# Layered graph network on one core: VectorE's last row groups without a loop, and another order of the first loads

**Profiler page.** One profiled execution on the slowest core, in us unless ns is written; L12 is line 12 of the kernel. 1 busy time (PEld: TensorE's weight loads), 2 busy tenths in 40 slices (PEclk: granted clock), 3 DMA queues, 4 the chain that ended last, 5 costly groups with the idle time before them and its releaser, 6 DMA issues.

```text
span 1150.7 us, 42492 instructions
## 1 busy us (share of the span) xinstructions
PE 1066.2 (93%) x16477; PEld 668.4 (58%) x16477; DVE 930.1 (81%) x1555; ACT 653.5 (57%) x1680; POOL 71.6 (6%) x131
## 2 busy tenths in 40 slices
PE   6599999999999976998999999999879899999995
PEld 4365666666666654655666666666456565555553
DVE  5998999999999964876878778787479767677676
ACT  1577687787878753322332323323257678788684
POOL 1400000000000000100110101101111100000000
PEclk9899999999999988999999999999989999999998
DMA  8999999999999505787889898988560396444301
GB/s 239 299 353 306 352 362 358 362 363 355 365 357 366 183 12 158 233 270 247 267 282 302 277 305 275 297 288 259 110 120 2 72 217 125 93 92 91 69 1 23
DMA packets 267025, 261.92 MB, mean 228 GB/s; under 512 B 26284, under 2 KB 266964, under 8 KB 266964
## 3 DMA queue, kind: packets, MB, share of 16 engines
q1 hardware_dynamic: 266964, 261.16, 74.7%
HBM read 232.28 MB, written 27.53 MB: 226 GB/s over the span
## 4 chain that ended last, share of the span: by engine, by line
PE 60%; DVE 28%; issue 6%; ACT 3%; SPq 1%; DMA 1%; DVEq 0%; POOL 0%; ACTq 0%; POOLq 0%
PE ps L471 17%; DVE at L978 16%; PE ps L513 15%; PE ps L659 8%; PE ps L691 7%; PE ps L693 7%; DVE hT L986 7%; PE ps L526 4%; PE ps L450 1%; DMA nat<-in_adj 1%; ACT work L736 1%; SPq L281 1%; PE ps L464 1%; PE ps L497 1%; DVE tv L1002 1%
## 5 line engine op out<-in xcount | busy, mean ns | idle before, releaser
L978 DVE STREAM_TRANSPOSE at<-nat 128x1024 f32<-128x1024 f32 x390 | 447.7, 1209 | 25.0 <-PE ps L526 24.7
L471 PE MATMUL ps<-nat,ez 128*64 128x256 f32 x3200 | 368.2, 389 | 17.9 <-ACT ps L755 8.0
L471 PEld LDWEIGHTS ps<-nat,ez 128*64 128x64 f32 x3200 | 234.6, 140 | 138.6 <-issue 26.7
L513 PE MATMUL ps<-at,tv 32*64 32x512 f32 x1280 | 301.2, 598 | 0.0
L513 PE MATMUL ps<-at,xT 32*64 32x512 f32 x3840 | 298.9, 598 | 0.0
L883 ACT ACTIVATE at<-ps 128x512 int16<-128x512 f32 (+1 forms) x480 | 218.4, 530 | 67.9 <-PE ps L693 67.6
L1234 DVE CAST wr<-at 128x512 fp32r<-128x512 bf16 (+1 forms) x480 | 173.6, 398 | 67.8 <-ACT at L883 51.3
L777 ACT ACTIVATE work<-at 128x1280 bf16<-128x1280 f32 x154 | 193.3, 1256 | 0.5
L513 PEld LDWEIGHTS ps<-at,xT 32*64 32x64 f32 x3840 | 123.7, 133 | 103.9 <-issue 102.9
L766 ACT ACTIVATE xT<-tv 32x128 f32<-32x128 f32 x480 | 147.5, 307 | 37.2 <-DVE tv L1108 31.6
L659 PE MATMUL ps<-wr,s 128*128 128x512 f32 (+1 forms) x480 | 133.7, 387 | 3.3 <-DVE wr L1234 3.3
(11 more groups left out here) (129 smaller groups left out, 698.5 us busy)
## 6 DMA issues: line engine op xcount, KB each, us to landing
nat<-in_adj SPq DMA_DIRECT2D x390, 512.0 KB, 6.8
mask_t<-hT SPq DMA_DIRECT2D x80, 320.0 KB, 6.3
nat<-mask_t SPq DMA_DIRECT2D x64, 320.0 KB, 6.7
at<-mask_t SPq DMA_DIRECT2D x16, 320.0 KB, 10.5
xa<-in_x SPq DMA_DIRECT2D x5, 256.0 KB, 3.7
ez<-xb SPq DMA_DIRECT2D x16, 80.0 KB, 2.2
out_x<-xa SPq DMA_DIRECT2D x16, 80.0 KB, 2.0
W<-in_L_gnn_W_u SPq DMA_DIRECT2D x2, 16.0 KB, 2.3
```

Source lines behind the costliest of these rows:

```text
L471: return mm(tacc[h * F:(h + 1) * F, 0:PW], ez[:, k, :], nat[:, k, :], start=opens, stop=(k >= K - 2), skip_group_check=True)
L513: last = mm(hacc[h * F:(h + 1) * F, q * BANK:(q + 1) * BANK], x_of_quadrant(par_, q, x, j), cols[:, h, :, :], start=(first and c == 0), st ...
L978: V.transpose(quad[par_][:, :, GK * grp:GK * (grp + 1), :].rearrange("p c k a -> p k c a"), nat[:, GK * grp:GK * (grp + 1), :].rearrange(" ...
```

**Starting point.**

- time, median of 3 runs (lowest to highest): 1147.77 us (1144.22 to 1152.26)
- the profiled execution: its own time, its span: 1152.41 us, 1150.7 us
- busy share of the span: PE, DVE, ACT, POOL: 93%, 81%, 57%, 6%
- granted clock of TensorE, mean: 0.969
- last load of panel 0 (the chain of waits: DMA `nat<-in_adj` 10.20 us from 18.51): landed at 28.71 us
- first mask of the first pass starts, last one starts no later than: 32.73 us, 397.2 us
- PE busy, DVE busy, data rate from 48 to 370 us: 313.87 and 309.64 of 322 us, 352 GB/s
- a panel of the first pass in the steady part (L978 at 309.25 and 327.29 us in the chain): 18.0 us

**Reference program.**

```python
# x: 5120 x 64 float32, adj: 5120 x 5120 float32 (0.3% of it not zero)
def _L0(x): u = p0 * p1 * (diag[:, None] * x @ W) + x       # one W, diag, par for rows < 2048, another above
            h = adj @ (adj.T @ u)
            return layernorm(h) * gamma + beta + x
def _L1(x): z = dinv[:, None] * (x @ W); return relu(dinv[:, None] * (adj.T @ z + z) + b)   # dinv from adj's column sums
def _L2(x): Ax = adj @ x; return 1 - 0.1 * x - 0.01 * sum(x * Ax, axis=1)
def _L3(x): rank = cumsum(adj != 0, axis=1)                 # the last 100 neighbours of each row,
            w = mask * where(pos > 0, 0.5 ** (k - pos), 0)  # each worth half of the next
            return w @ (x @ weight) + bias
for layer in (_L0, _L1, _L2, _L3): x = layernorm(x + layer(x))
```

**Modification.** VectorE's loop over the row groups 1 to 3 becomes a Python loop, so that its instructions are written out; the other engines keep theirs. SyncE issues the five loads of x first and then the first panel. The small early loads and `beta` go to ScalarE's queue. GpSimd makes the identity first, with a semaphore of its own, and makes `2 x + beta` in five pieces, each once its piece of x has landed. VectorE's five pieces of layer 0's operand (`make_e`) are mixed with the first turns of panel 0.

```diff
@@ sync
-            load_x(0)
-            sp.wait_ge(made_zero, 1)
-            load_weight(0, W_u, in_Wu)
-            load_x(1)
-            sp.dma_start(dg[0:KU, :], ...)      # and dg[KU:K], par twice
-            load_x(2)
-            load_weight(1, W_i, in_Wi)
-            for b in range(3, NB):
+            for b in range(NB):
                 load_x(b)
...
             for grp in range(NG):
                 load(0, grp)
-            for i, v in enumerate((gamma, beta, b1, b3)):
+            for i, v in ((0, gamma), (2, b1), (3, b3)):
@@ gpsimd
+            pool.wait_ge(in_beta, 16)
             for b in range(NB):
+                blk = slice(b * KB, (b + 1) * KB)
                 pool.wait_ge(in_x[b], 16)
-            pool.wait_ge(in_late, 16 * 8)
-            pool.tensor_scalar(xb[:, :, :], xa[:, :, :], 2.0, None, ALU.mult).then_inc(u_ready, 1)
-            pool.wait_ge(u_ready, 1)
-            pool.tensor_tensor(xb[:, :, :], xb[:, :, :], ...beta over K..., ALU.add).then_inc(u_ready, 1)
+                pool.tensor_scalar(xb[:, blk, :], xa[:, blk, :], 2.0, None, ALU.mult).then_inc(u_ready, 1)
+                pool.wait_ge(u_ready, 2 * b + 1)
+                pool.tensor_tensor(xb[:, blk, :], xb[:, blk, :], ...beta over KB..., ALU.add).then_inc(u_ready, 1)
+            pool.wait_ge(in_late, 16 * 7)
@@ scalar
-            act.wait_ge(consts, 12)
+            act.wait_ge(made_zero, 1)
+            for w, semaphore, i in ((W_u, in_Wu, 0), (W_i, in_Wi, 1)):
+                for h in range(2):
+                    act.dma_start(W2[...], w).then_inc(semaphore, 16)
+                if i == 0:
+                    ...                          # dg twice, par twice
+            act.dma_start(rows[:, 1, :], beta...).then_inc(in_beta, 16)
+            act.wait_ge(ident_ready, 2)
@@ vector
+                if isinstance(p, int) and p == 0:
+                    for b in range(NB):
+                        make_e(b)
+                        if b >= 2:
+                            turn_quads(0, p, par_, range(b - 2, b - 1))
+                    turn_quads(0, p, par_, range(NB - 2, TAKE))
+                else:
+                    turn_quads(0, p, par_, range(TAKE))
...
             row_group(0, True)
-            before = done[0]
-            with dve.Fori(1, Q) as r:
-                done[0] = before + (r - 1) * FINISH_LINKS
+            for r in range(1, Q):
                 row_group(r, False)
-            done[0] = before + (Q - 1) * FINISH_LINKS
```

More of the change, by code:

```diff
@@ L140, in resnorm_kernel @@
         in_late = sem("in_late")
+        in_beta = sem("in_beta")
+        ident_ready = sem("ident_ready")
         made_zero = sem("made_zero")
@@ L297, in _ @@
                 load(0, grp)
-            for i, v in enumerate((gamma, beta, b1, b3)):
+            for i, v in ((0, gamma), (2, b1), (3, b3)):
                 sp.dma_start(rows[:, i, :], v.rearrange("(a n) -> a n", a=1).broadcast_to([P, F])).then_inc(in_late, 16)
+            sp.wait_ge(made_zero, 1)
             for i, w in enumerate((W1, W3)):
@@ L355, in _ @@
             pool.memset(W2[:, :, :], 0.0).then_inc(made_zero, 1)
-            pool.memset(ident[:, :], 0.0).then_inc(consts, 1)
+            pool.memset(ident[:, :], 0.0).then_inc(ident_ready, 1)
+            pool.wait_ge(ident_ready, 1)
+            pool.affine_select(out=ident[:, :], in_=ident[:, :], compare_op=ALU.not_equal, fill=1.0,
+                               base=0, pattern=[[-1, P]], channel_multiplier=1).then_inc(ident_ready, 1)
             pool.memset(center[:, :], -1.0 / F).then_inc(consts, 1)
@@ L359, in _ @@
             pool.memset(rest[:, :], -STEP).then_inc(consts, 1)
-            pool.wait_ge(consts, 4)
-            pool.affine_select(out=ident[:, :], in_=ident[:, :], compare_op=ALU.not_equal, fill=1.0,
-                               base=0, pattern=[[-1, P]], channel_multiplier=1).then_inc(consts, 1)
+            pool.wait_ge(consts, 3)
             pool.affine_select(out=upto[:, :], in_=upto[:, :], compare_op=ALU.is_ge, fill=0.0,
@@ L369, in _ @@
                                base=0, pattern=[[1, P]], channel_multiplier=-1).then_inc(consts, 1)
-            pool.wait_ge(consts, 7)
+            pool.wait_ge(consts, 5)
             pool.memset(center[0:F, F:P], 0.0).then_inc(consts, 1)
             pool.memset(center[F:P, 0:F], 0.0).then_inc(consts, 1)
-            pool.wait_ge(consts, 9)
+            pool.wait_ge(consts, 7)
             pool.affine_select(out=center[:, :], in_=center[:, :], compare_op=ALU.not_equal, fill=1.0 - 1.0 / F,
@@ L381, in _ @@
                                base=0, pattern=[[-1, P]], channel_multiplier=1).then_inc(consts, 1)
+            pool.wait_ge(in_beta, 16)
             for b in range(NB):
+                blk = slice(b * KB, (b + 1) * KB)
                 pool.wait_ge(in_x[b], 16)
-            pool.wait_ge(in_late, 16 * 8)
-            pool.tensor_scalar(xb[:, :, :], xa[:, :, :], 2.0, None, ALU.mult).then_inc(u_ready, 1)
-            pool.wait_ge(u_ready, 1)
-            pool.tensor_tensor(xb[:, :, :], xb[:, :, :],
-                               rows[:, 1, :].rearrange("p (a f) -> p a f", a=1).broadcast_to([P, K, F]),
-                               ALU.add).then_inc(u_ready, 1)
+                pool.tensor_scalar(xb[:, blk, :], xa[:, blk, :], 2.0, None, ALU.mult).then_inc(u_ready, 1)
+                pool.wait_ge(u_ready, 2 * b + 1)
+                pool.tensor_tensor(xb[:, blk, :], xb[:, blk, :],
+                                   rows[:, 1, :].rearrange("p (a f) -> p a f", a=1).broadcast_to([P, KB, F]),
+                                   ALU.add).then_inc(u_ready, 1)
+            pool.wait_ge(in_late, 16 * 7)
             pool.wait_ge(v_ready[0], NB)
@@ L602, in turn_group @@
                 if s == 0 and i == 0:
+                    pe.wait_ge(consts, 10)
                     pe.wait_ge(centerg_ready, 1)
@@ L620, in turn_group @@
                     last.then_inc(hg_back, 1)
-            pe.wait_ge(consts, 12)
+            pe.wait_ge(ident_ready, 2)
             turn_x(0, 0, 0, xa, bank_of(0))
@@ L646, in _ @@
                     first_group(1, 0, grp, True)
-                pe.wait_ge(in_late, 16 * 8)
+                pe.wait_ge(in_late, 16 * 7)
                 project_x(1, b, norm_bank(b), 2)
@@ L808, in main_out @@
                     ins.then_inc(hT_ready[s], 2)
-            act.wait_ge(consts, 12)
+            act.wait_ge(made_zero, 1)
+            for w, semaphore, i in ((W_u, in_Wu, 0), (W_i, in_Wi, 1)):
+                for h in range(2):
+                    act.dma_start(W2[h * F:(h + 1) * F, i, h * F:(h + 1) * F], w).then_inc(semaphore, 16)
+                if i == 0:
+                    act.dma_start(dg[0:KU, :], diag_u.rearrange("(k p) -> k p", p=P)).then_inc(in_factors, 16)
+                    act.dma_start(dg[KU:K, :], diag_i.rearrange("(k p) -> k p", p=P)).then_inc(in_factors, 16)
+                    for n, v in enumerate((par_u, par_i)):
+                        act.dma_start(par[:, 2 * n:2 * n + 2],
+                                      v.rearrange("(a n) -> a n", a=1).broadcast_to([P, 2])).then_inc(in_factors, 16)
+            act.dma_start(rows[:, 1, :], beta.rearrange("(a n) -> a n", a=1).broadcast_to([P, F])).then_inc(in_beta, 16)
+            act.wait_ge(ident_ready, 2)
             for b in range(NB):
@@ L945, in _ @@
             dve.wait_ge(in_factors, 16 * 4)
+            dve.wait_ge(made_zero, 1)
             link(V.tensor_tensor(sm[:, 6, 0:1], par[:, 0:1], par[:, 1:2], ALU.mult))
@@ L956, in bank, with make_e @@
                 return hacc[:, b * BANK:(b + 1) * BANK].rearrange("p (n f) -> p n f", n=KB)
-            for b in range(NB):
+            def make_e(b):
                 dve.wait_ge(xw_done[0], b + 1)
@@ L993, in first_panel @@
                     dve.wait_ge(deg_done, (p - 1) * C)
-                turn_quads(0, p, par_, range(TAKE))
+                if isinstance(p, int) and p == 0:
[6 more added lines that the diff above has]
+                    turn_quads(0, p, par_, range(TAKE))
                 take(0, p)
@@ L1007, in _ @@
             first_panel(0, 0)
-            dve.wait_ge(consts, 12)
+            dve.wait_ge(consts, 10)
             V.tensor_reduce(same_b, ident[:, :].rearrange("p (q b) -> p b q", q=Q), AX_X, ALU.add).then_inc(same_b_ready, 1)
             first_panel(1, 1)
-            dve.wait_ge(in_late, 16 * 8)
+            dve.wait_ge(in_late, 16 * 7)
             V.tensor_tensor(centerg[:, :].rearrange("p (n f) -> p n f", n=2), center[:, :].rearrange("p (n f) -> p n f", n=2),
@@ L1062, in make_z @@
                                 ALU.mult).then_inc(v_ready[1], 1)
-            dve.wait_ge(u_ready, 2)
+            dve.wait_ge(u_ready, 2 * NB)
             for t in range(NB + 2):
@@ L1224, in finish @@
                     dve.wait_ge(y_ready, r * NC + (NC if whole else c + 1))
-            FINISH_LINKS = NC * (1 + 2 + 1 + 1 + 1 + 4)
             def row_group(r, first):
```

**Estimate beforehand.** VectorE and TensorE together were taken to bound the first pass, TensorE the row groups. 12 us (start) + 4.4 (loop turns) + 0.6 (clock) = 17 us, so 1147.8 - 17 = 1131 us; range 1122 to 1142 us.

**After the run.** New time over old: 0.9871, so faster.

| | before | changed | ratio (95% interval) |
|---|---|---|---|
| time, median (lowest to highest), 4 runs each | 1146.88 us (1144.22 to 1152.26) | 1132.14 us (1129.17 to 1136.49) | 0.9871 (0.9828 to 0.9915) |
| the same two, timed again | 1148.08 us (7 runs) | 1131.76 us (4 runs) | 0.9858 (0.983 to 0.9886) |
| span of the profiled execution, granted clock | 1150.7 us, 0.969 | 1127.5 us, 0.979 | |

The change is worth 14.8 us by the first pair (0.0129 x 1146.88) and 16.3 us by the second. The two profiles stand 23.2 us apart, but the changed one is the fastest execution of its four and the other, at 1152.41 us, is slower than all four of this table; so the spans are not to be subtracted, only stretches of them.

What follows compares the result with a forecast made beforehand.

Steps and rivals of the forecast that it cites:

- 9.1 us on this: Start, VectorE's masks of panel 0: GpSimd's two operations on xb cost VectorE about 9.1 us, all counted as gained.
- the step that VectorE and TensorE, and not the loads, set the pace of the first pass: First pass: VectorE and TensorE limit it together, without VectorE waiting for loads, so the start's 12 us reach its end.
- 4.4 us for the two stalls: End, both loop turns: VectorE idles 2.72 and 2.87 us, needs about 0.5 us written out; 4.4 us come back.
- the clock term: End, after the second stall: perhaps 1 us of lower clock comes back, entered in the sum as 0.6 us.
- The term that missed: Start, first panel's loads: issued about 4.5 us earlier, of which 3 us were counted as gained.
- this delay: Start: GpSimd's pieces hold VectorE's operand pieces, ScalarE's late first copy delays them; some 1142 us, no chance of its own.
- the terms of the row groups: End, row groups: 4.4 us from VectorE's idle at the loop's turns and 0.6 us of lower clock.
- The reverse that was feared: First pass, started earlier: loads, not engines, pace it; some 1142 us, or 1150 with late instructions; no chance of its own.

**Why the prediction was right, and which of its terms were off.**

The forecast was 17 us less, 1131 us; the medians are 1132.14 and 1131.76 us. The largest part comes neither from the loop nor from the order of the loads, but from when GpSimd works.

**Main cause.** GpSimd made `2 x + beta` in two operations that ran beside VectorE's masks of the first panel and held them up. The four masks took 5.67 + 9.38 = 15.05 us, and take 1.49 + 4.29 = 5.78 us in the changed kernel, where GpSimd's last piece ends at 26.8 us and the first mask starts at 33.6 us: 9.3 us less. When only this work was moved away, in the otherwise old kernel, the time fell by 9.6 us (ratio 0.9916, 0.9888 to 0.9944). When the changed kernel got the two whole operations back, three masks took 15.88 us in place of 4.29, and the first pass's last mask came at 397.9 us, where it was 398.6 us before and 389.2 us changed. The forecast put 9.1 us on this; that step was right. So was the step that VectorE and TensorE, and not the loads, set the pace of the first pass, so that a shift of its start reaches its end: from the end of panel 0's masks to the last mask of the pass it is 349.2 to 351.7 us in all eight traces, and the 8.44 us of lead that the changed kernel has at the first of these marks are 9.4 us at the second.

The Trainium skill, page "SBUF — State Buffer", section "Who interferes with whom", says that VectorE shares one pair of SBUF ports with GpSimd and that tensor_scalar can take a mode that needs it, in which case whoever is second is fully blocked. The traces agree. In the kernel before, the first mask began 4.33 us before GpSimd's doubling of x ended and took 5.67 us, 4.18 more than its 1.49; the other three began 5.18 us before GpSimd's addition of `beta` ended and took 9.38 us, 5.09 more than their 4.29. In the kernel that had the two operations back, GpSimd's doubling began while a mask ran and took 7.42 us in place of 6.67, so the waiting goes both ways. The same page of the Trainium skill says that tensor_reduce is not touched on this chip; a reduction of 8.15 us ran beside 6.67 us of GpSimd, and takes 8.14 us without it. And the same section of the Trainium skill says that an operation with two inputs in SBUF contends with a GpSimd instruction that reads SBUF. For the operand additions, 0.69 us alone, the traces agree where they began beside GpSimd's addition (1.04 to 1.49 us); beside its doubling, which reads SBUF as well, they took 0.69 to 1.05 us, half of them no longer than alone. The products, which read one input from PSUM, kept 0.65 to 0.69 us.

**Second cause.** VectorE stood still for 2.72 and 2.87 us at the two turns of its loop over row groups, after TensorE and ScalarE had passed theirs. Written out, row groups 1 to 3 take 67.99, 67.97 and 67.09 us in place of 70.27, 70.42 and 68.83 us; with the loop alone written out the time fell by 5.9 us (ratio 0.9949, 0.9925 to 0.9973). The forecast had 4.4 us for the two stalls and 0.6 us for a lower clock after the second. The groups that end with a stall gave 2.3 + 2.4 = 4.7 us, so that term was right; the clock term was too small. After the second stall TensorE's granted clock was 0.79 on the mean of 8 us, with matmuls of 0.65 us in place of 0.39, the lower of its two levels, and that group was 1.7 us longer. In the changed kernel the same 8 us have 1.00.

That the loop's turn makes VectorE stand still is shown by the kernel in which only the loop was changed. That it waits there for its instructions is argued, from the DMA view. The instruction queue q14 of the kernel before has one transfer in each of the two idle spells (windows 993.6 to 995 us and 1064 to 1067.4 us):

```profile
q14 instruction: 1, 0.01, 1.5%
...
q14 instruction: 1, 0.01, 1.0%
```

Over the whole span this queue moved 29 packets in all three traced kernels that have VectorE's loop, and 22 or 23 in the five without it, while the other instruction queue moved 32 in each; with only VectorE's loop written out it went from 29 to 22, so the packets that fall away are VectorE's. The Trainium skill, page "Runtime: NRT & Kernel Launch", section "Instruction fetch mechanics", says that a taken branch to a place outside the short window of loaded instructions forces such a fetch before the engine can go on. The traces agree with it as far as they go, with 2.7 to 3.0 us of idle at each of the six turns traced. TensorE kept its loop and showed no such idle: in the changed kernel it was busy for all 8 us from 976 to 984 us, where the first looped group ends. Why VectorE stands and TensorE does not, and what the length of the loop's body does, was not tried.

**The term that missed.** The forecast had panel 0's loads issued 4.5 us earlier and counted 3 us of that as gained. They are issued 3.1 us earlier (5.19 in place of 8.28 us), and TensorE is done with the panel at 28.64 us, where it was 29.84 us. Yet VectorE's copy of the product, which the rest waits for, came at 30.77 us in place of 29.89, because now VectorE is the later of the two. ScalarE first issues nine loads and so makes its first copy at 7.95 us in place of 6.78; the operand work starts at 11.65 us in place of 10.50; and GpSimd's pieces stretch three of VectorE's additions beside them by 0.6 to 0.8 us each. The forecast had named this delay among the ways in which hardly more than the end's 4 us would be left; it was there, but small. In three traces of the new start the copy came at 28.4, 28.9 and 30.8 us, so from 1.5 us earlier to 0.9 us later than in the kernel before; without GpSimd's pieces it came at 27.8 and 28.1 us, so the pieces cost 0.3 to 3.0 us. The old order has a spread too: 29.9 us twice, and 30.8 us in the kernel where only GpSimd's work was moved away. At the last mask of the pass the new start stood at 389.2, 389.3 and 387.6 us, against 388.8 us for the old order with GpSimd's work out of the way. In no trace are the 3 us there; the term is -0.9 to 1.5 us. The medians do not settle it: the new start alone gave 12.2 us (8.4 to 16.0) and GpSimd's move alone 9.6 us (6.4 to 12.9).

**The sum.** 9.3 us (masks) + (-0.9 to 1.5) us (loads) + 6.3 us (row groups) = 14.7 to 17.1 us, where 17 was forecast and 14.8 and 16.3 us were measured. The load term was at least 1.5 us too large and the terms of the row groups together 1.3 us too small, which helped the total; that it came so near is in part luck. The reverse that was feared, that loads set the pace of the first pass, did not come: from 48 to 370 us the changed kernel moved 357 GB/s, and its last mask kept the whole lead.

The 23.2 us between the two profiles are more than the sum by some 7 us. These lie in the stretch between the last mask and the row groups, 528.8 us before and 521.3 us changed, with a granted clock of 0.91 and 0.96 in its first 140 us. With the same new start and the loop put back it took 528.4 us at 0.90; in the changed kernel, profiled again, 521.5 us at 0.96. The medians do not hold these 7 us. What sets the clock there stays open.

**What to carry to other kernels.**

Work that was given to GpSimd because it is idle has a price where it meets VectorE operations that it holds up: look at which operation lies beside it, and put it beside block turns, reductions and waits, not beside masks. VectorE's jump back over its long loop body cost it 2.7 to 3.0 us here, so where several engines loop together, see which one is last at the turn, and write out that engine's loop alone. Of an earlier load, count only what the next thing after it in line lets through.

**What the runs showed of the hardware that was not expected.**

- Beside GpSimd three masks took 15.88 us in place of 4.29, but block turns were not touched: eight took 9.12 us beside nothing, and two took 2.36 us with GpSimd's doubling beside them, where they take 2.34 to 2.36 us alone.
- GpSimd's doubling of a piece (1.49 us or more) held VectorE's operand additions only near its start. Five additions that began 0.10 to 0.43 us after it took 0.73 to 1.05 us and all ended 1.15 or 1.16 us after its start; five that began 0.67 to 1.46 us after it took their usual 0.69 us. The mask that began 4.33 us before the end of the whole doubling lost 4.18 us.
- GpSimd pays as well. Its whole addition took 5.62 us beside a reduction and 6.70 or 6.73 us beside masks, its whole doubling 6.67 us, and 7.42 us where a mask was running at its start. In pieces of a fifth they took 1.27 to 1.93 us each, so 15.2 us for all ten in the changed kernel, in place of 13.4 us for the two before.
- In the kernel before, TensorE stood for 2.1 and 2.2 us at the two turns, and only the second time were its matmuls at 0.65 us afterwards; two other kernels with the loop showed the same second turn. Why not the first is not known.
